# Gathers addressed straight from the source numbers on GpSimd, and a finished tile's row work spread over four steps

## The edit

Two parts.

1. **GpSimd.** The loop of gathers is written out, 324 of them, and each takes its addresses from its own column of `src_i`, which is loaded once before the loop. The wait on `idx_ready` and ScalarE's copies into `idx` are gone from the main path. (Both stay in a path for inputs whose targets are spread too far, which these inputs don't take.)
2. **VectorE.** `tile_rows` becomes four steps that stand behind different additions: `tile_bias` behind that of chunk `rows_at(t)` − 3, `tile_sum` behind `rows_at(t)` as before, `tile_spread` (moments and the request for the square root) behind `rows_at(t)` + 2, `tile_normed` (reciprocal and normalised rows) behind `rows_at(t)` + 4. For tile 8 the last two stand behind the last chunk, 323. For tile 9, after the loop, all four follow one another. TensorE's transposes move from chunk `rows_at(t)` + 5 to + 7, the gate's matmuls from + 8 to + 10.

```diff
-            def gathers(n, h):
-                pool.wait_ge(S["idx_ready"], n + 1)
+            def gathers(n, rows_of):
                 for j in range(BCH):
                     pool.wait_ge(S["mm_done"], n * BCH + j + 1)
                     pool.nop(nofuse=True)
                     pool.indirect_dma_start(xg[:, j].rearrange("p s f -> p (s f)"), None, xs_d,
-                                            bass.IndirectOffsetOnAxis(idx[:, h, j:j + 1], 0)).then_inc(g[j], 16)
-            with pool.Fori(0, NB // 2) as i:
-                for h in range(2):
-                    gathers(i * 2 + h, h)
+                                            bass.IndirectOffsetOnAxis(rows_of[:, j:j + 1], 0)).then_inc(g[j], 16)
+            pool.wait_ge(S["src_in"], 32)
+            for n in range(NB):
+                gathers(n, src_i[:, n * BCH:(n + 1) * BCH])
...
-                next_rows(n, n % 2, (n + 2) * BCH)
...
-                        if c == rows_at(t) + 5:
+                        if c == rows_at(t) + 7:
                             transpose_tile(t)
-                        if c == rows_at(t) + 8:
+                        if c == rows_at(t) + 10:
                             logits(t)
...
-            def tile_rows(t):
+            def tile_bias(t):
                 ...
                 link(V.tensor_tensor(xt_, xt_, hb[0:r_, :], ALU.add))
+            def tile_sum(t):
+                r_ = rows(t)
                 dve.wait_ge(S["tile_mm"], t + 1)
                 ...
+                V.tensor_tensor(xo[0:r_, t % 2, :], (ps[6] if t < NT - 1 else ps[0])[0:r_, :], xt[0:r_, t % 2, :], ALU.add).then_inc(S["xt_used"], 1)
+            def tile_spread(t):
                 dve.wait_ge(S["xt_used"], t + 1)
-                moments(t, xo_)
-                inverse_std(t, t + 1)
-                normalize(t, xh2[0:r_, t, :], xo_).then_inc(S["tile_ready"], 1)
+                moments(t, xo[0:rows(t), t % 2, :])
+                V.engine_nop().then_inc(S["std_req"], 1)
+            def tile_normed(t):
+                roots[0] += 1
+                dve.wait_ge(S["std_done"], roots[0])
+                link(V.reciprocal(rstd[:, t:t + 1], std[:, t:t + 1]))
+                normalize(t, xh2[0:rows(t), t, :], xo[0:rows(t), t % 2, :]).then_inc(S["tile_ready"], 1)
...
                     for t in range(NT - 1):
+                        if n * BCH + j == rows_at(t) - 3:
+                            tile_bias(t)
                         if n * BCH + j == rows_at(t):
-                            tile_rows(t)
+                            tile_sum(t)
+                        if n * BCH + j == min(rows_at(t) + 2, NCH - 1):
+                            tile_spread(t)
+                        if n * BCH + j == min(rows_at(t) + 4, NCH - 1):
+                            tile_normed(t)
```

More of the change, by code:

```diff
@@ L428, in _ @@
                             for h in range(2):
-                                gathers(r * (NSTEP * NB) + w * NB + i * 2 + h + NB, h)
+                                n = r * (NSTEP * NB) + w * NB + i * 2 + h
+                                pool.wait_ge(S["idx_ready"], n + 1)
+                                gathers(n + NB, idx[:, h, :])
                         for u in range(2):
@@ L496, in _ @@
             middle(NT - 1)
-            act.wait_ge(S["src_in"], 32)
-            for h in range(2):
-                nc.scalar.copy(idx[:, h, :], src_i[:, h * BCH:(h + 1) * BCH]).then_inc(S["idx_ready"], 1)
             nc.scalar.memzero(slot(0)).then_inc(S["ring_zero"], 1)
@@ L569, in _ @@
             with act.If(extra > 0):
+                act.wait_ge(S["src_in"], 32)
+                for h in range(2):
+                    nc.scalar.copy(idx[:, h, :], src_i[:, h * BCH:(h + 1) * BCH]).then_inc(S["idx_ready"], 1)
                 with act.Fori(0, extra) as r:
@@ L1237, in fold @@
                 dve.wait_ge(S["folded"], t + 1)
-            def tile_rows(t):
+            def tile_bias(t):
                 r_ = rows(t)
-                xt_, xo_ = xt[0:r_, t % 2, :], xo[0:r_, t % 2, :]
+                xt_ = xt[0:r_, t % 2, :]
                 dve.wait_ge(S[f"xt_in{t % 2}"], 16 * (t // 2 + 1))
@@ L1249, in tile_rows @@
                     dve.wait_ge(S[f"tile_out{t % 2}"], 16 * (t // 2))
-                V.tensor_tensor(xo_, (ps[6] if t < NT - 1 else ps[0])[0:r_, :], xt_, ALU.add).then_inc(S["xt_used"], 1)
+                V.tensor_tensor(xo[0:r_, t % 2, :], (ps[6] if t < NT - 1 else ps[0])[0:r_, :], xt[0:r_, t % 2, :], ALU.add).then_inc(S["xt_used"], 1)
+            def tile_spread(t):
                 dve.wait_ge(S["xt_used"], t + 1)
-                moments(t, xo_)
-                inverse_std(t, t + 1)
-                normalize(t, xh2[0:r_, t, :], xo_).then_inc(S["tile_ready"], 1)
+                moments(t, xo[0:rows(t), t % 2, :])
[5 more added lines that the diff above has]
+                normalize(t, xh2[0:rows(t), t, :], xo[0:rows(t), t % 2, :]).then_inc(S["tile_ready"], 1)
             def rounds_known():
@@ L1306, in _ @@
                     rounds_known()
-            tile_rows(NT - 1)
+            tile_bias(NT - 1)
+            tile_sum(NT - 1)
+            tile_spread(NT - 1)
+            tile_normed(NT - 1)
             extra = window_rounds(dve, 0)
```

## What the kernel has to compute

```python
def _L0_gnn_ref(x, bases, w_comp, h_bias, norm, src, dst, etype):
    weight = jnp.einsum('rb,bio->rio', w_comp, bases)      # 32 relations from 8 bases of 512 x 512
    h_rel = jnp.einsum('ni,rio->rno', x, weight)
    msg = h_rel[etype, src] * norm
    out = jax.ops.segment_sum(msg, dst, num_segments=n_nodes)
    return out + h_bias
...
x = x + _L0_gnn_ref(_layernorm(x), ...)      # then _L0_ffn on _layernorm(x), and two layers more
```

## The kernel as it stood

| | us |
|---|---|
| three timed runs | 1165.69, 1166.1, 1175.27 |
| their median | 1166.1 |
| the profiled execution | 1168.99 |
| its span | 1167.4 |
| TensorE busy / VectorE busy / GpSimd busy | 1017.8 / 726.4 / 408.1 |

### Profiler output for the unedited kernel

How to read it: one execution, slowest core, us unless ns; L and a number is a source line. 1 busy time by engine, 2 the same in 40 slices (tenths; PEclk the granted TensorE clock), 3 DMA queues, 4 the chain that set the end, 5 groups by cost and what they waited for, 6 DMA issues and landing times.

```text
span 1167.4 us, 22239 instructions
## 1 busy us (share of the span) xinstructions
PE 1017.8 (87%) x8213; PEld 653.9 (56%) x8213; DVE 726.4 (62%) x1647; ACT 214.8 (18%) x360; POOL 408.1 (35%) x451
## 2 busy tenths in 40 slices
PE   0367889898989998999987699999995999997998
PEld 0356556565657665666643566656553444444887
DVE  7878677656667766766631888888755444202554
ACT  4510010101010101010001422322333111000441
POOL 2456456555556554656500232333204300000000
PEclk9987899999989999999998589999998999998999
DMA  7799788777877877878720636556545310002320
GB/s 211 242 367 389 248 271 258 235 244 242 265 241 250 264 249 232 274 242 259 234 73 16 214 98 198 168 172 196 188 135 168 92 44 29 1 0 67 129 73 36
DMA packets 74039, 213.45 MB, mean 183 GB/s; under 512 B 10837, under 2 KB 23665, under 8 KB 73949
## 3 DMA queue, kind: packets, MB, share of 16 engines
q0 software_dynamic: 31536, 143.41, 38.4%
q1 hardware_dynamic: 39405, 63.66, 16.8%
q10 hardware_dynamic: 3008, 5.13, 1.2%
HBM read 190.27 MB, written 21.89 MB: 182 GB/s over the span
## 4 chain that ended last, share of the span: by engine, by line
PE 71%; issue 9%; DMA 9%; DVE 8%; ACT 1%; POOL 1%; DVEq 1%; POOLq 0%; SPq 0%; ACTq 0%
PE ps L757 20%; PE ps L737 8%; PE ps L994 7%; DMA mid<-xs_d,idx 7%; PE ps L900 6%; PE ps L887 5%; PE ps L1020 4%; PE ps L1035 4%; PE ps L963 3%; PE ps L970 3%; PE ps L740 2%; PE ps L739 2%; PE ps L868 1%; DVE cnt L1538 1%; DVE stats L1054 1%
## 5 line engine op out<-in xcount | busy, mean ns | idle before, releaser
L414 POOL DMA_INDIRECT mid<-xs_d,idx x324 | 314.6, 971 | 266.5 <-PE ps L740 122.3
L757 PE MATMUL ps<-big 128*128 128x512 f32 (+1 forms) x640 | 305.4, 623 | 17.4 <-DVE big L1230 15.0
L737 PE MATMUL ps<-cb,mid 128*128 128x112 bf16 x2592 | 221.9, 216 | 43.7 <-issue 18.8
L1228 DVE TENSOR_TENSOR big<-ps,big 128x224 f32 x324 | 126.9, 392 | 158.0 <-PE ps L740 119.0
L737 PEld LDWEIGHTS ps<-cb,mid 128*128 128x128 bf16 x2592 | 167.5, 98 | 88.9 <-issue 58.9
L739 PE MATMUL ps<-cb,mid 128*128 128x56 bf16 x1296 | 208.9, 193 | 0.0
L740 PE MATMUL ps<-cb,mid 128*128 128x56 bf16 x1296 | 206.3, 190 | 0.0
L757 PEld LDWEIGHTS ps<-big 128*128 128x128 f32 (+1 forms) x640 | 118.8, 195 | 144.6 <-issue 129.1
L1230 DVE TENSOR_TENSOR big<-ps,big 128x224 f32 x324 | 127.0, 392 | 11.1
L452 POOL DMA_INDIRECT big<-xn_d,tok_i x48 | 66.1, 1377 | 185.6 <-PE ps L877 110.1
L740 PEld LDWEIGHTS ps<-cb,mid 128*128 128x128 bf16 x1296 | 130.8, 101 | 0.0
(11 more groups left out here) (224 smaller groups left out, 1087.7 us busy)
## 6 DMA issues: line engine op xcount, KB each, us to landing
mid<-in_f_w SPq DMA_DIRECT2D x48, 512.0 KB, 5.0
ye_d<-mid SPq DMA_DIRECT2D x16, 624.0 KB
big<-in_bases SPq DMA_DIRECT2D x8, 1024.0 KB, 14.1
mid<-xs_d,idx POOLq DMA_INDIRECT x324
big<-et_d SPq DMA_DIRECT2D x12, 216.0 KB, 6.3
mid<-in_x SPq DMA_DIRECT2D x3, 768.0 KB, 10.1
big<-in_x SPq DMA_DIRECT2D x9, 256.0 KB, 2.7
x_d<-big ACTq DMA_DIRECT2D x9, 256.0 KB, 4.7
```

The lines of the kernel that those rows point to most:

```text
L414: pool.indirect_dma_start(xg[:, j].rearrange("p s f -> p (s f)"), None, xs_d, bass.IndirectOffsetOnAxis(idx[:, h, j:j + 1], 0)).then_inc(g ...
L737: MM(wide.rearrange("p (c m) -> p c m", c=2), xg[:, j, s, f * P:(f + 1) * P], cb[:, h, 0:2, j].rearrange("p c b w -> p c (b w)"), start=s ...
L757: ins = MM(bank[0:rows(t), :], slot3(t)[:, k * NBASE + base, 0:rows(t)], bases_s[base][:, k, :], start=base + k == 0, stop=base == NBASE - ...
L1228: V.tensor_tensor(a, both[:, 0], a, ALU.add).then_inc(S["half_done"], 1)
```

## A guess before measuring

TensorE was taken to bound tiles of 30, while tiles of 36 lost time to waits and a lowered clock. Gains 13.2 + 2.5 + 11.7 + 8.9 + 1.5 = 37.8 us gave 1130, range 1120 to 1147.

## On the chip

New time over old: 0.968, so faster.

The changed kernel takes 1133.1 us (median of 4 runs, 1131.1 to 1133.9) against 1166.6 for the kernel before (1165.7 to 1175.3): ratio 0.968, 95% interval 0.965 to 0.971. That is faster, 3 us above the 1130 forecast. The profiled execution took 1133.85 us, its span 1132.3; the span before was 35.1 us longer. All of that lies in the edge loop: the first base product behind the last chunk stands at 565.32 us where it stood at 600.92, 35.6 earlier.

What follows compares the result with a forecast made beforehand.

Steps and rivals of the forecast that it cites:

- Waits for lines 1230 and 1250: TensorE's first products waiting for VectorE's addition (1230) and bank-freeing sum (1250) at tile ends: 13.2 and 2.5 us go.
- Gathers: Behind tiles 1, 3 and 5, three TensorE stalls of 3.9 us go with GpSimd's wait for row numbers: 11.7.
- the writing out: GpSimd's gathers written out instead of looped: 0.95 us with a gap of 0.30 either way, no gain and no loss.
- Clock: Five slow base products in tiles 1 to 7 return to full speed, 8.9 us; chunks ahead of three, 1.5 together.
- a wait makes the next product slow: Base products behind stalls ran partly at 1.2 GHz, not 2.4, so a stall is paid again in slower work.
- What moves: VectorE's spread row work still keeps up; the later transposes have 2.0 us to spare for the normalised rows, cost nothing.
- The short waits for gathers: TensorE's short gather waits in tiles of 36, 1.9 us in six and shorter ones, were left in place.
- The margin that I worked out for GpSimd: In a tile of 36, GpSimd's gathers take 45.0 us against TensorE's 51.3, 6 us to spare.
- The start: The edge loop's start, 46 to 172.5 us, waits for transfers, not row numbers: no gain from the gather change.
- VectorE holding up GpSimd: Rival: gathers issued beside VectorE's bias and normalised rows are delayed, eight tiles lose 9.9 us, 1141; chance 0.08.
- The pace rival: Written-out gathers slow GpSimd; above 1.72 us each it bounds the loop: no change 1160 (chance 0.04), slower 1195 (0.04).

Runs made afterwards that it cites:

- the gathers alone: Against the kernel before, only the gathers changed as in the whole change; row work in one piece and transposes as they were: 1154.4 us, ratio 0.986.
- the loop kept: Changed kernel, but gathers in a hardware loop, addresses from a table of three batches that ScalarE fills one batch earlier: 1133.0 us, ratio 0.967.
- the row work alone: Kernel before with only the row work in four steps and transposes two chunks later; hardware loop and ScalarE's copies stay: 1198.9 us, ratio 1.024.
- eight buffers: Changed kernel with eight landing buffers for gathers instead of six, for chunks 48 to 297: 1118.5 us, ratio 0.955.
- the bias alone: Gathers as changed; of the row work only the bias moved, three additions earlier, transposes where they were: 1141.5 us, ratio 0.977 to the kernel before.

## Afterwards

### Why the prediction was right, and where not

**Waits for lines 1230 and 1250.** Right. 13.3 and 2.5 went, 13.2 and 2.5 were forecast; the one left behind tile 8 measures 1.7, forecast 1.8.

**Gathers.** Right: the stalls went with the wait for the row numbers, and the run with the gathers alone shows that this was their cause. The run with the loop kept shows that the early numbers matter, not the writing out, for which I had put nothing.

**Clock.** Right in kind: four of five slow products are at 3.52 and the fifth at 4.64, so 1.1 is left of the 8.9. The run of the row work alone shows the other direction: more stalls, a lower granted clock, and more time than the waits add up to. The rule "a wait makes the next product slow" is not shown: with the gathers alone TensorE has four waits of 2.6 and only two products of 5.40.

**What moves.** Right. The rows came 8.0 us after the sum's start, 8.4 forecast, and line 768 shows no wait in the loop; without the move it loses 13.2.

**The short waits for gathers.** This term failed. I left them at some 4 us in the three tiles of 36. They come to 9.9: 2.5 + 4.7 + 2.7 over 51.3. TensorE's list has 5.1 of waits for gathers from 165 to 640 us; 1.6 is the slow product behind the longest of them with the chunk ahead of it; and the rest are pauses too short for the list, which the profile counts as busy (52.49 in the first of these tiles, 51.17 with eight buffers). One such pause is before the chunk at 219.90, whose first product starts 0.25 after the last one before it began, where 0.03 is usual.

In the trace of before these waits were small while TensorE stood for 27 us at the tiles' ends. My reading is that gathers could get ahead in those stops and now cannot. The run with the gathers alone speaks for it. There TensorE still stands for line 1230 at the end of each tile of 36, 2.6, 2.8 and 2.6:

```profile
217.64:272.63 54.99, 52.03 (x652) 35.45 (x653) 41.35 (x108) 6.66 (x6) 36.11 (x38) 1.00 0.85 277
...
320.95:376.82 55.87, 52.03 (x653) 35.47 (x653) 41.43 (x108) 6.66 (x6) 36.23 (x38) 1.00 0.86 272
```

With the third, 55.6, these tiles are 4.5 over the bound and those waits together, about the 4 that I had assumed. The row steps take the 8.1 of waits away, but the three tiles get only 2.7 shorter: waits for gathers, and the slow product behind one of them, take the place of the rest. The longest of them in the changed kernel, with its gather:

```profile
320.39 0.94 POOL L413 DMA_INDIRECT mid<-xs_d,src_i  x1 [1.21 <-PE ps L740]
...
327.76 0.27 PE L737 MATMUL ps<-cb,mid 128*128 128x112 bf16 x2 [1.17 <-DMA mid<-xs_d,src_i]
```

TensorE's last product on that buffer ended at 319.64, so the buffer took 8.1 to be used again. At the chunks in tiles 1 to 7 that wait for their gather this time is 6.7 to 8.7; without a wait TensorE comes round to a buffer in as little as 6.35. The run with eight buffers shows the part that counts, that with more room to land these waits vanish and with them the whole 10 us. The margin that I worked out for GpSimd, 45.0 of 51.3 busy, was true and beside the point: a gather was not short of GpSimd's time but of the time between a buffer coming free and its rows being there.

**The start.** 2.6 forecast, 6.2 measured. The surplus of 3.6 hides most of the 5.9 missed above, so that the total came within 3 us of the forecast is in part luck. I cannot give the surplus to the change: the stretch of tile 0, from its first product to that of tile 1, is 61.80 before and 57.12 after, but 60.28 with the loop kept, where only the source of the addresses differs from the changed kernel, 59.91 with the bias alone, 58.22 with the gathers alone, and 57.88 with the row work alone, which keeps the late copies. These are single executions, and what sets this stretch stays open.

**The rivals.** VectorE holding up GpSimd exists in small: seven gathers that start beside the bias, those of tiles 0 to 5 and 7, take 1.38 and not 0.95. (At tile 6 the gather starts 0.01 ahead of the bias and takes 0.95.) One at tile 1, and the next:

```profile
208.37 1.38 POOL L413 DMA_INDIRECT mid<-xs_d,src_i  x1 [0.30 <-PE ps L740]
210.05 0.95 POOL L413 DMA_INDIRECT mid<-xs_d,src_i  x1 [0.30 <-issue]
```

The bias runs from 208.25 to 208.93, so 0.56 of it is left when this gather starts, and the gather is 0.43 longer. It costs the end nothing that shows: the kernel with eight buffers has the same 1.38, and from tile 1 on TensorE waits for no gather. The Trainium skill, "SBUF — State Buffer", section "SBUF: two separate sides", has the two exclude each other for the whole instruction. The traces agree in kind but show less than the whole: 0.43 of the 0.56 left here, and in the earlier trace rows 0.25 with some 0.33 left of the first of three instructions of 0.45 each, an estimate from their 1.35. I had sized this rival on the 0.25, which belongs to a shorter instruction. The pace rival is out: a gather takes 983 ns on average and the gap is 0.30, as before.

### What to carry to other kernels

When a long wait goes, ask which shorter wait stood in its shadow: work out not only each engine's busy time for the stretch, but the time from a buffer coming free to its data being used, and compare it with how long the faster loop takes to come round to that buffer. Two edits that share an engine with an in-order queue (here ScalarE: root, clearing, copy) can have opposite signs alone and together, so neither is judged by itself. And if a loop waits for small tables, filling them a batch earlier can be worth as much as writing the loop out.

### What was not expected of the hardware

Gathers pause on GpSimd at places that the program does not show. Two rows, the first at gather 113 of the changed kernel, the second at gather 221 of it:

```profile
223.23 1.09 POOL L413 DMA_INDIRECT mid<-xs_d,src_i  x1 [1.87 <-issue]
...
392.20 0.95 POOL L413 DMA_INDIRECT mid<-xs_d,src_i  x1 [2.28 <-issue]
```

They are 108 gathers apart. The second is in all ten traces, at gather 221 or, with eight buffers, 219, and 2.2 to 3.4 us long; the kernel before has it too (2.28, at 415.37 us). The first is in the seven programs whose gathers are written out, 1.9 to 4.3 us, and with the loop kept as 1.61 put down to a copy for which that gather does not wait. It is missing only in the kernel before and with the row work alone, where GpSimd had stood for 6.5 and 9.4 us five gathers earlier. So neither belongs to the writing out. The cause is open. And a gather that waits for a clearing just before it on GpSimd begins 0.76 us after that one ends, where two gathers without such a wait stand 0.30 apart.
